# Relative attention: near terms shared with GpSimd, stored by head group, and the quad loop reordered

## What was changed

It touches `relative_attend` only. GpSimd makes the last quarter of batch 0's near terms (queries 48 to 63 of each block), VectorE the rest in two pieces (32 and 16). Each store of near terms becomes four, one for each head group, with a semaphore for each group: VectorE's pieces are issued by ScalarE, after its early chunk copies, and GpSimd's by GpSimd. For batches 1 to 3 GpSimd now computes and stores in two halves. Four more chunks are made ahead of the loop, and the other 20 in two of every three quads, at another place in each engine's order; `turn_heads` goes to the end of TensorE's pass, with two buffers for `headT`.

```diff
--- before.py
+++ after.py
@@ -119,6 +119,8 @@
 BIAS_COLS = 1664
 FIRST_KEY = {t: NEAR_AT[t] - (2 * t - 1) * 64 for t in range(T4)}
 NEAR_PIECES = ((0, 32), (32, 64))
+FIRST_PIECES = ((0, 32), (32, 48))
+SHARED = 48
 TAB_SPAN = 2 * MARGIN + TABLE_ROWS * S
 
 
@@ -956,7 +958,8 @@
         QUADS = GROUPS_ALL * T4
         SLOTS_ = 6
         ROW_BUFS = 4
-        EARLY = 2 * BATCH_CHUNKS
+        EARLY = 2 * BATCH_CHUNKS + 4
+        LATE = {1 + 3 * (cn - EARLY) // 2: cn for cn in range(EARLY, B * BATCH_CHUNKS)}
 
         stats, mv = sb("stats", [P, TILES, 6]), sb("mv", [P, TILES, 2])
         rstd, newton = sb("rstd", [P, TILES]), sb("newton", [P, 5, TILES])
@@ -969,7 +972,7 @@
         bias = sb("bias", [P, GROUP, BIAS_COLS])
         prob, neg_top = sb("prob", [P, SLOTS_, S]), sb("neg_top", [P, SLOTS_])
         probT = sb("probT", [P, 2, GROUP, T4, P])
-        headT = sb("headT", [P, P])
+        headT = sb("headT", [P, 2, P])
         rate = sb("rate", [P, GROUP])
 
         ps_s = ps("ps_s", [P, GROUP, S])
@@ -984,7 +987,8 @@
         tab_psum, rows_ready = sem("tab_psum"), sem("rows_ready")
         rows_out = [sem(f"rows_out{k}") for k in range(ROW_BUFS)]
         rows_in, far_out = sem("rows_in"), sem("far_out")
-        near_out = kept.enter_context(nc.semaphore(f"{name}_near_out"))
+        near_out = [kept.enter_context(nc.semaphore(f"{name}_near_out{g}")) for g in range(GROUPS)]
+        near_first = [sem(f"near_first{g}") for g in range(GROUPS)]
         near_steps, near_dve, near_pool = sem("near_steps"), sem("near_dve"), sem("near_pool")
         tiles_in = [sem(f"tiles_in{k}") for k in range(2)]
         bias_in = [sem(f"bias_in{t}") for t in range(T4)]
@@ -1005,10 +1009,6 @@
 
         def chunk_side(m):
             return m // (TABLE_CHUNKS + 1), m % (TABLE_CHUNKS + 1)
-
-        def late_quad(cn):
-
-            return cn - EARLY + 1
 
         def view(what, offset, *dims):
             t = what[:, :].tensor
@@ -1030,6 +1030,17 @@
                     view(rows_k, ROW_OF[pk] * NARROW + at - NARROW_AT[ROW_OF[pk]], (1, q1 - q0), (1, width)), ALU.add)
             return last
 
+        def store_near(queue, b, q0, q1, out):
+            n, rows_, part = (q1 - q0) // 8, P // GROUPS, 64 * WIN
+            for g in range(GROUPS):
+                dst = bass.AP(dram["near"].tensor, (b * P + g * rows_) * part + q0 * WIN,
+                              [(part, rows_), (8 * WIN, n), (1, 8 * WIN)])
+                src = bass.AP(near[:, :].tensor, g * rows_ * part + q0 * WIN, [(part, rows_), (8 * WIN, n), (1, 8 * WIN)])
+                queue.dma_start(dst, src).then_inc(out[g], 16)
+
+        def stores_of(batches):
+            return 1 + len(NEAR_PIECES) * (batches - 1)
+
         with nc.Block() as block:
 
             @block.sync
@@ -1108,7 +1119,7 @@
                 sp.wait_ge(aside.blocks_out, 16 * aside.BLOCK_STORES)
                 for part in range(4):
                     store_far(0, part)
-                for cn in range(2 * TABLE_CHUNKS, EARLY):
+                for cn in range(2 * TABLE_CHUNKS, 2 * BATCH_CHUNKS):
                     store_chunk(cn)
                     if cn == BATCH_CHUNKS + 5:
                         wait_stored(BATCH_CHUNKS)
@@ -1130,20 +1141,24 @@
                         if n:
 
                             sp.wait_ge(neg_ready, 16 * (n - 1) + 4 * (t + 1))
-                        if g == 0 and t == 0:
-                            sp.wait_ge(near_out, 16 * (len(NEAR_PIECES) + b))
+                        if t == 0:
+                            if b == 0:
+                                sp.wait_ge(near_first[g], 16 * len(FIRST_PIECES))
+                            sp.wait_ge(near_out[g], 16 * stores_of(b + 1))
                         load_bias(n, t)
-                        for cn in range(EARLY, B * BATCH_CHUNKS):
-                            if n and late_quad(cn) == 4 * (n - 1) + t:
-                                store_chunk(cn)
+                        if n == 0:
+                            store_chunk(2 * BATCH_CHUNKS + t)
+                        elif 4 * (n - 1) + t in LATE:
+                            store_chunk(LATE[4 * (n - 1) + t])
                         if g == 0 and b + 1 < B:
 
                             if t == 0:
                                 wait_stored(BATCH_CHUNKS * (b + 1) + 2 * TABLE_CHUNKS)
                                 if b == 0:
-                                    sp.wait_ge(near_dve, len(NEAR_PIECES))
+                                    sp.wait_ge(near_dve, len(FIRST_PIECES))
+                                    sp.wait_ge(near_pool, 1)
                                 else:
-                                    sp.wait_ge(near_pool, b)
+                                    sp.wait_ge(near_pool, 1 + len(NEAR_PIECES) * b)
                             for m in range(t, 2 * TABLE_CHUNKS, T4):
                                 load_rows(b + 1, m)
                         if g == 1 and b + 1 < B:
@@ -1151,17 +1166,13 @@
 
             @block.gpsimd
             def _(pool):
-                def store_near(b, q0, q1):
-                    n = (q1 - q0) // 8
-                    dst = bass.AP(dram["near"].tensor, b * (P * 64 * WIN) + q0 * WIN, [(64 * WIN, P), (8 * WIN, n), (1, 8 * WIN)])
-                    pool.dma_start(dst, view(near, q0 * WIN, (8 * WIN, n), (1, 8 * WIN))).then_inc(near_out, 16)
+                def wait_near_stored(batches):
+                    for g in range(GROUPS):
+                        pool.wait_ge(near_first[g], 16 * len(FIRST_PIECES))
+                        pool.wait_ge(near_out[g], 16 * stores_of(batches))
 
                 pool.wait_ge(xn_ready, T4)
                 pool.memset(bias[:, :, :], 0.0).then_inc(filled, 1)
-                for k, (q0, q1) in enumerate(NEAR_PIECES):
-                    pool.wait_ge(near_dve, k + 1)
-                    store_near(0, q0, q1)
-
                 steps = 0
 
                 def between(last):
@@ -1170,14 +1181,20 @@
                     last.then_inc(near_steps, 1)
                     pool.wait_ge(near_steps, steps)
 
+                pool.wait_ge(rows_in, 16 * ROW_LOADS)
+                near_part(pool, SHARED, 64, between).then_inc(near_pool, 1)
+                pool.wait_ge(near_pool, 1)
+                store_near(pool, 0, SHARED, 64, near_out)
+
                 for b in range(1, B):
                     pool.wait_ge(rows_in, 16 * ROW_LOADS * (b + 1))
 
-                    pool.wait_ge(near_out, 16 * (len(NEAR_PIECES) + b - 1))
-                    near_part(pool, 0, 64, between).then_inc(near_pool, 1)
-                    pool.wait_ge(near_pool, b)
-                    store_near(b, 0, 64)
-                pool.wait_ge(near_out, 16 * (len(NEAR_PIECES) + B - 1))
+                    wait_near_stored(b)
+                    for k, (q0, q1) in enumerate(NEAR_PIECES):
+                        near_part(pool, q0, q1, between).then_inc(near_pool, 1)
+                        pool.wait_ge(near_pool, len(NEAR_PIECES) * (b - 1) + k + 2)
+                        store_near(pool, b, q0, q1, near_out)
+                wait_near_stored(B)
 
             @block.scalar
             def _(act):
@@ -1211,6 +1228,10 @@
                 for cn in range(2 * TABLE_CHUNKS, EARLY):
                     copy_rows(cn, ps_s[:, cn % 4, :])
 
+                for k, (q0, q1) in enumerate(FIRST_PIECES):
+                    act.wait_ge(near_dve, k + 1)
+                    store_near(act, 0, q0, q1, near_first)
+
                 def copy_turned(u):
 
                     act.wait_ge(turned_psum, u + 1)
@@ -1225,12 +1246,14 @@
 
                 def copy_heads(q):
                     act.wait_ge(weighed, q + 1)
-                    if q:
-
-                        act.wait_ge(heads_turned, q)
-                    nc.scalar.copy(headT[:, :], ps_c[:, 0:P]).then_inc(headT_ready, 1)
+                    if q >= 2:
+
+                        act.wait_ge(heads_turned, q - 1)
+                    nc.scalar.copy(headT[:, q % 2, :], ps_c[:, 0:P]).then_inc(headT_ready, 1)
 
                 for q in range(QUADS + 3):
+                    if q in LATE:
+                        copy_rows(LATE[q], ps_g[:, :])
                     if 1 <= q <= QUADS:
                         copy_turned(4 * (q - 1))
                         copy_turned(4 * (q - 1) + 1)
@@ -1242,9 +1265,6 @@
                     if q < QUADS:
                         exp(4 * q + 2)
                         exp(4 * q + 3)
-                    cn = EARLY + q - 1
-                    if EARLY <= cn < B * BATCH_CHUNKS:
-                        copy_rows(cn, ps_g[:, :])
 
             @block.vector
             def _(dve):
@@ -1285,7 +1305,7 @@
                     done(last)
 
                 dve.wait_ge(rows_in, 16 * ROW_LOADS)
-                for q0, q1 in NEAR_PIECES:
+                for q0, q1 in FIRST_PIECES:
                     near_part(dve, q0, q1, between).then_inc(near_dve, 1)
 
                 def copy_turned(u):
```

(26 more changed lines are left out.)

## What the kernel has to compute

```python
scores = jnp.einsum('bhqd,bhkd->bhqk', q, k) / scale
pos_k = (rel_embeddings @ Wk + bk).reshape(2 * ATT_SPAN, nH, d)
c2p_att = jnp.einsum('bhqd,hpd->bhqp', q, pos_k)
c2p = jnp.take_along_axis(c2p_att, c2p_pos, axis=-1)
p2c_att = jnp.einsum('bhkd,hpd->bhkp', k, pos_k)
p2c = jnp.swapaxes(jnp.take_along_axis(p2c_att, p2c_pos, axis=-1), -1, -2)
scores = scores + (c2p + p2c) / scale
probs = jax.nn.softmax(scores, axis=-1)
ctx = jnp.einsum('bhqk,bhkd->bhqd', probs, v)
```

## Where the time went without the edit

| | us |
|---|---|
| median of 3 runs | 875.99 (874.79 to 876.86) |
| the profiled execution | 871.52, span 869.7 |
| busy: PE, DVE, ACT, POOL | 598.4, 556.9, 431.2, 221.9 |
| first addition of the quad loop starts | 197.23 |
| last additions of the loop start | 505.7 |
| VectorE in a quad: close, two copies, four additions | 0.41, 1.28, 2.46 |
| VectorE's two halves of batch 0's near terms end | 171.5, 181.0 |
| their stores issued, and time to land | 171.83 and 181.32, 10.7 at least |
| stores of batches 1 to 3 to landing, median | 20.3 |
| last two chunks of the early ones stored | 174.12, 174.71 |
| wait of VectorE before the addition at 426.77 | 4.88 |

### Profiler output for the unedited kernel

The page is one execution under the profiler, slowest core; times in us unless marked ns, Lnnn a source line. Parts: engine busy times, 40 slices in busy tenths (PEclk is TensorE's granted clock), DMA queues, the critical chain, the costliest instruction groups (busy, mean ns, idle before and its releaser), DMA issues. The chain is left out here.

```text
span 869.7 us, 16700 instructions
## 1 busy us (share of the span) xinstructions
PE 598.4 (69%) x5246; PEld 422.3 (49%) x5246; DVE 556.9 (64%) x1957; ACT 431.2 (50%) x916; POOL 221.9 (26%) x267
## 2 busy tenths in 40 slices
PE   4269937807999997999899962505973562674771
PEld 3148933404555664666566642404972351443461
DVE  7502234636777776899799947731237999445897
ACT  2024524306788886788688841202542343354432
POOL 1723422000930490067000016271442002002000
PEclk9979977857999999999999986556995755999655
DMA  8349625889899959996945200834531000000001
GB/s 254 103 136 365 208 74 161 290 330 245 231 367 250 290 161 364 230 233 207 297 116 142 74 14 0 235 103 147 177 110 45 1 0 1 1 0 1 0 0 49
DMA packets 132133, 130.74 MB, mean 150 GB/s; under 512 B 29152, under 2 KB 109040, under 8 KB 131408
## 3 DMA queue, kind: packets, MB, share of 16 engines
q1 hardware_dynamic: 126208, 97.27, 40.6%
q0 software_dynamic: 3728, 31.36, 9.3%
q10 hardware_dynamic: 2112, 1.05, 0.4%
HBM read 73.38 MB, written 52.88 MB: 145 GB/s over the span
## 5 line engine op out<-in xcount | busy, mean ns | idle before, releaser
L1307 DVE CUSTOM_DVE_ANT_0 l0am_prob<-l0am_ps_s,l0am_bias 128x512 f32<-128x512 f32 x256 | 161.9, 688 | 67.5 <-PE l0am_ps_s L1384 39.1
L1223 ACT ACTIVATE l0am_prob<-l0am_prob,l0am_neg_top 128x512 f32<-128x512 f32 x256 | 172.2, 729 | 26.6 <-DVE l0am_neg_top L1307 26.6
L1396 PE MATMUL l0am_ps_t<-c_ident,l0am_prob 128*128 128x128 f32 x1024 | 139.7, 280 | 0.0
L1396 PEld LDWEIGHTS l0am_ps_t<-c_ident,l0am_prob 128*128 128x128 f32 x1024 | 115.3, 143 | 16.7 <-issue 15.6
L1384 PE MATMUL l0am_ps_s<-l0am_ks,l0am_qs 32*128 32x512 f32 x512 | 75.0, 656 | 37.3 <-DVE l0am_neg_top L1307 28.7
L1217 ACT COPY l0am_probT<-l0am_ps_t 128x512 f32<-128x512 f32 x128 | 69.2, 590 | 54.7 <-PE l0am_ps_t L1396 54.7
L691 DVE COPY l0f_xsT<-l0f_psT 128x128 f32<-128x128 f32 x46 | 13.4, 292 | 111.0 <-PE l0f_psT L775 84.5
L1294 DVE COPY l0am_probT<-l0am_ps_t 128x512 f32<-128x512 f32 x128 | 82.0, 683 | 3.7 <-PE l0am_ps_t L1396 3.7
L566 ACT ACTIVATE l0f_h<-l0f_psU,l0f_experts 128x128 f32<-128x128 f32 x184 | 52.5, 369 | 44.9 <-PE l0f_psU L785 29.8
L1409 PE MATMUL l0am_ps_c<-l0am_probT,l0am_v 128*9 128x128 f32 x2048 | 68.6, 275 | 0.9 <-issue 0.9
L1021 POOL TENSOR_TENSOR l0am_near<-l0am_rows_q,l0am_rows_k 128x352 f32<-128x352 f32 (+7 forms) x24 | 31.3, 1339 | 136.8 <-DMA l0am_rows_k<-position_k 136.8
(11 more groups left out here) (307 smaller groups left out, 1036.9 us busy)
## 6 DMA issues: line engine op xcount, KB each, us to landing
l0am_bias<-near_terms SPq DMA_DIRECT2D x128, 192.0 KB, 4.3
near_terms<-l0am_near POOLq DMA_DIRECT2D x3, 6144.0 KB, 20.3
l0f_mine<-l0f_experts SPq DMA_DIRECT2D x46, 256.0 KB
l0am_rows_k<-position_k SPq DMA_DIRECT2D x16, 448.0 KB, 6.7
near_terms<-l0am_near POOLq DMA_DIRECT2D x2, 3072.0 KB, 11.3
position_q<-l0am_rows SPq DMA_DIRECT2D x20, 224.0 KB, 4.0
l0am_rows_q<-position_q SPq DMA_DIRECT2D x20, 224.0 KB, 4.8
position_k<-l0am_rows SPq DMA_DIRECT2D x20, 224.0 KB, 4.2
```

What stands on the lines that cost most here:

```text
L1223: nc.scalar.activation(prob[:, k, :], prob[:, k, :], ACT.Exp, bias=neg_top[:, k:k + 1], scale=-1.0)\
L1307: dve.tensor_tensor_reduce(out=prob[:, k, :], in0=ps_s[:, j, :], in1=bias[:, j, at:at + S], scale=-1.0, scalar=HUGE, op0=ALU.add, op1=ALU.min,
L1396: last = pe.transpose(ps_t[:, u % 2, i, :], prob[:, u % SLOTS_, i * P:(i + 1) * P], ident[:, :])
```

## Expected

The prediction took TensorE to set the attention loop's pace, 4.22 us per plain quad. Its terms, -3.6 - 11 + 6.5 + 1, gave about -7 to -8 us, hence 868 us, range 857 to 879.

## On the chip

The kernel now needs 4.5% more time.

The changed kernel takes 913.73 us (median of 10 runs, 909.16 to 918.50) where the kernel before took 874.48 us beside it. The ratio is 1.0447, with a 95% interval of 1.0420 to 1.0474: slower by 39 us, against a forecast of 868 us and a range up to 879.

A forecast was written before the change was run, and what follows sets the result against it.

The forecast's parts named there:

- Two half stores of some 10 us each: Near-term stores in the attention loop: halving the 6.1 MB, 20 us stores wins 11 of about 14 us lost.
- the two places that had lost 14 us before: Near-term stores issued at 324.47 and 406.34 us, where loads crawl and VectorE idles 7.41 and 4.88 us, plus smaller gaps.
- The start should change by +1 us: Start of the near terms: stores issued near 180 instead of 171.83, first addition about 1 us later than 197.23.
- VectorE was to finish 3 us sooner: Start, batch 0's near terms: VectorE's share, less the quarter given to GpSimd, ends about 3 us sooner.
- Turning the heads at the end of TensorE's pass: Plain quads: VectorE's closing, copies and additions follow in one chain, 4.35 us instead of 4.22, losing 6 to 7 us.
- Four chunks out of the loop: Table chunks moved ahead of the attention loop, where VectorE idles 16.21 us: saves about 4 x 0.9 = 3.6 us.
- The other side: Strongest opposing case: loads stay starved, the VectorE chain costs 7 us, the start 3 us; about 882 us; slower given 0.18.

## Review

### Why the prediction was wrong

**The main cause: each store of near terms became four transfers of 32 neighbouring partitions, and those are slow.** The change took 913.73 us against 874.48 before. With the same four transfers laid over all 128 partitions it took 877.61 us, and with four transfers of 32 partitions each, every fourth one, 876.38 us: by the ratios to before (1.0447, 1.0046 and 1.0052) some 35 of the 39 us are this. In the kernel before, that division alone cost 61 us (932.92 against 872.05). The packets of near terms took 68.7 us of transfer-engine time per MB in the changed kernel, 39.8 before, and 40.5 with every fourth partition at the same packets and bytes. The Trainium skill, page "SBUF — State Buffer", section on the DMA port swizzle, states that partitions 0 to 31 reach 8 of the memory's 16 ports, and that a transfer of 1 MiB over them was measured at 189 GB/s against 328 for all 128 partitions, a factor of 1.7. The runs agree: 68.7 / 40.5 = 1.69 in the changed kernel, 75.3 / 39.8 = 1.89 in the kernel before. By that page's table every fourth partition touches all 16 ports, and that run was quick.

**Two half stores of some 10 us each, with arithmetic between them, should leave the loads inside their slack, worth 11 us (this step failed).** I took the bytes and the halves into account, and carried the rate of the old stores (6.1 MB in 20.3 us) over to transfers of another shape. The packets of the first half store of batch 1 ran from 243.7 to 261.2, 17.5 us, and those of the second from 263.1 to 280.4: nearly no pause was left. With every fourth partition they ran 9.9 and 9.3 us, with 9.5 us between them. At the slow rate the gaps grew and new ones came: the quad loop took 329.0 us, with quick transfers 305.5 and 306.7. That the halves help once they are quick is borne out: with quick transfers no quad after the opening is held up, and the two places that had lost 14 us before lose nothing. The waits were not all of the kind I had in mind: four of the six gaps behind the opening begin with TensorE standing (12.4 us in all) for no wait that the profile shows. Each time it went on 1.4 to 1.6 us after a packet of the instruction queue had ended, so it most likely waited for instructions.

**The start should change by +1 us (wrong: +9.1 us from the near terms to the first addition).** With four quick transfers over all 128 partitions it is 37.2 us instead of 35.3, so 7.2 of the 9.1 us are the transfers again, and my +1 was near the rest. ScalarE began to issue VectorE's stores at 176.6, not near 180, but the eight of them took it until 188.3. One term of it failed: VectorE was to finish 3 us sooner by giving up a quarter. It finished 21.0 us after its start instead of 19.1, as its first piece took 15.0 us beside GpSimd where it took 9.6 alone. The Trainium skill, page "SBUF — State Buffer", section on the two separate sides, says that a VectorE instruction with two inputs in that memory and a GpSimd instruction that reads it contend for one shared pair of ports, which one of them locks while the other waits. In this trace both engines slowed down beside each other, which agrees with it: GpSimd took 14.8 us for a quarter, where it made a half in 16.6 us without such VectorE work.

**Turning the heads at the end of TensorE's pass should cost 6 to 7 us, 4.35 us for a quad without a table chunk (right way, too small).** By its own numbers that is 44 x 0.13 = 5.7 us. Measured: 4.54 us a quad, and 4.22 with the turn put back. I followed the chain from the turned heads through VectorE's closing, copies and additions. I overlooked that TensorE's own next turns wait for those copies, which free the PSUM they write, so the ring is closed earlier and through a saturated engine. It costs 11 to 14 us where transfers are quick (putting it back took the kernel from 877.61 to 863.24 us, the loop from 305.5 to 294.9). With slow transfers, putting it back gave 6 us (907.44 us), and the loop only 1.0: what the quads save, the waits for tiles and bias take again.

**Four chunks out of the loop should save 3.6 us (no run did it alone).** With quick transfers and the early turn, three quads with two chunks take 14.65 us and three without 12.66, so the term stands at 1.0 us for each chunk. (The kernel before shows 5.11 us for a quad with a chunk, not the 5.13 I wrote, which changes nothing.) But the first five quads took 33.5 us there, where they took 28.4 before; TensorE waited 3.8 us of it for a key tile (until 222.50), a wait the kernel before does not have. The SyncE queue now stores four chunks between the first bias and row loads there; which of those delays the quads was not tried.

**The other side.** My sentence on it, that the loads would stay starved because the same bytes flow in the same period, gave 882 us. The loads did stay starved, but not for that reason: the same bytes in the same halves, moved at the quick rate, starved none after the opening quads. Priced with unchanged transfer rates, even it was 32 us short.

The later stages, which the change does not touch, took 326.4 us in the profiled execution before and 330.6 after; these 4 us stay unexplained.

### What to carry to other kernels

When a store is cut for earlier hand-over, cut it along the free dimension, or take every fourth partition: here a block of 32 neighbours gave up some 40% of the rate (68.7 against 40.5 us of engine time per MB), and loads beside it paid too. Price a transfer by a row of the same shape; bytes and a rate from a 128-partition transfer are not enough. When an engine stands in the middle of a group of like instructions and the profile names no wait, look at the instruction queue's packets as well as at the tiles. When an instruction moves to the end of an engine's pass, follow what it releases until it comes back to the same engine, buffer releases included, for the slowest such ring sets the period.

### What the runs showed of the hardware that was not expected

- Which 32 partitions a transfer reads matters by a factor of 1.69 at equal packets and bytes (68.7 against 40.5 us of engine time per MB), and in the kernel before by 1.89 against whole stores (75.3 against 39.8). Whether all of it lies in the read of the on-chip memory was not told apart from the order of the rows written, which changed with it.
- Other transfers suffer: beside 6.1 MB in such transfers, a chunk store took 15.19 us to issue, a bias load issued at 351.50 landed at 385.87, and VectorE idled for 16.59 us.
- Instructions seem to suffer as well. With 32 neighbouring partitions TensorE stood four times, 12.4 us in all, in the middle of its work with no wait shown, and went on 1.4 to 1.6 us after a 16 KB packet of the instruction queue had ended; with such stores in the kernel before, it did so three times. With the early turn and slow transfers, and with quick transfers, there is no such wait of over 1.4 us in the loop.
- Cut into four transfers of 128 partitions, of 768 KB each, the near terms took 43.1 us of engine time per MB against 39.8 in whole stores, and the kernel with them lost no time to stores after its opening quads.
- VectorE's additions with two inputs in the on-chip memory ran at 0.64 of their pace beside GpSimd's (9.6 us became 15.0), so a quarter handed over bought nothing: VectorE was done after 21.0 us instead of 19.1.
